# The first stage's start and end reordered, and depthwise taps of 16 rows in the last stage, in a two-layer convolution and attention kernel

### What is the reference?

```python
# layer 0
e = depthwise3x3(x + position, conv_w) + conv_b
xf = layernorm_over_channels(e) * ln_g + ln_b
q, k, v = relu(xf @ Wq.T), relu(xf @ Wk.T), xf @ Wv.T
out = (q @ (k.T @ v)) / clip(q . sum(k), 1e-6)        # per head
x = out @ proj_w.T + proj_b + x
# layer 1
q, k, v = conv1x1(W_qkv, x)
out_s = conv1x1(W_proj_s, softmax(q k^T * scale) v + depthwise3x3(v, W_dw))
out_f = conv1x1(W_proj_f, irfft2(rfft2(x) * rfft2(conv1x1(W_ff2, gelu(conv1x1(W_ff1, x))))))
y = x + out_s * sigmoid(conv1x1(W_gfs, out_f) + b_gfs) + out_f * sigmoid(conv1x1(W_gsf, out_s) + b_gsf)
```

### What was edited?

In the first stage the two weights `q0` and `k0` are loaded ahead of the image's second piece, the other eleven behind its fourth; the weights are transposed and copied in four groups, at steps 1, 6, 9 and 18, and what `prepare` derives is computed at step 26 and taken up after VectorE's last tap. ScalarE's lags for the squares, the normalisation and the scaling go from 7, 8, 9 to 5, 6, 7. The q of chunks 23 and later (before 25) is made after the loop, interleaved with the last k and context steps. In the last stage each VectorE tap covers two pieces, 16 rows, in one instruction. New semaphores are left out below, and so are blank and unchanged lines.

```diff
@@ -243,8 +243,8 @@
         def seeds(n): return (32, 34)[n % 2]
-        first_held, early_held = 25, 4
-        def xf(t): return 18 + t % 2 if t < first_held else (32, 33, 29, 31, 15, 18, 19)[t - first_held]
+        first_held, tail_held, early_held = 23, 4, 7
+        def xf(t): return 18 + t % 2 if t < first_held + 2 else (29, 31, 15, 32, 33, 34, 35)[t - first_held - 2]
         def k_t(t): return 20 + t % 2
@@ -333,6 +333,9 @@
+        def quad(slot):
+            return ring[:, slot:slot + 4, :].rearrange("p s n -> p (s n)").rearrange("p (r n) -> p r n", n=W)
+
@@ -542,10 +549,12 @@
         pieces_ahead = 8
-        n_setup, n_small = 1 + len(WEIGHTS), len(VECTORS) - 1 + 4
+        early_weights, group = 2, 4
+        n_setup, n_small = 1 + len(WEIGHTS) - early_weights, len(VECTORS) - 1 + 4
         nat = plane_b[:, H - len(WEIGHTS):H, :]
-        turned_weights = bank[:, 3:7, :].rearrange("p a (k n) -> p (a k) n", n=128)
+        turned_early = bank[:, 3, :].rearrange("p (k n) -> p k n", n=128)
+        turned_group = bank[:, 7, :].rearrange("p (k n) -> p k n", n=128)
@@ -561,14 +570,17 @@
             sp.dma_start(squares[:, 0:2, :], squares_d[:, 0:2, :]).then_inc(squares_in, 16)
+            for i in range(early_weights):
+                sp.dma_start(nat[:, i, :], w[WEIGHTS[i]]).then_inc(early_loads, 16)
             load_piece(1)
-            sp.wait_ge(x_in[1], 16)
-            for i, name in enumerate(WEIGHTS):
-                sp.dma_start(nat[:, i, :], w[name]).then_inc(loads, 16)
+            load_piece(2)
+            moved(sp, placed, 0)
+            load_piece(3)
+            for i in range(early_weights, len(WEIGHTS)):
+                sp.dma_start(nat[:, i, :], w[WEIGHTS[i]]).then_inc(loads, 16)
             sp.dma_start(squares[:, 2:, :], squares_d[:, 2:, :]).then_inc(loads, 16)
-            for n in range(2, pieces_ahead):
-                if n > 2:
-                    moved(sp, placed, n - 3)
+            for n in range(4, pieces_ahead):
+                moved(sp, placed, n - 3)
                 load_piece(n)
@@ -651,22 +663,33 @@
+            def turn_some(first, last, to):
+
+                for i in range(first, last):
+                    ins = nc.tensor.transpose(to[:, i - first, :], nat[:, i, :], square("ident"))
+                ins.then_inc(weights_turned, 1)
+
...
-                if t != 1:
+                if t == 1:
+                    pe.wait_ge(early_loads, 16 * early_weights)
+                    turn_some(0, early_weights, turned_early)
+                if t == 6:
+                    pe.wait_ge(loads, 16 * n_setup)
+                    turn_some(early_weights, early_weights + group, turned_group)
+                if t == 9:
+                    pe.wait_ge(weights_set, 2)
+                    turn_some(early_weights + group, early_weights + 2 * group, turned_group)
+                if t == 18:
+                    pe.wait_ge(lows_set, 1)
+                    turn_some(early_weights + 2 * group, len(WEIGHTS), turned_group)
+
+            def prepare(t):
+
+                if t != 26:
                     return
-                pe.wait_ge(loads, 16 * n_setup)
                 pe.wait_ge(small_loads, 16 * n_small)
-                for i in range(len(WEIGHTS)):
-                    last = nc.tensor.transpose(bank[:, 3 + i // 4, (i % 4) * 128:(i % 4 + 1) * 128],
-                                               nat[:, i, :], square("ident"))
-                last.then_inc(pe_ready, 1)
-
-            def prepare(t):
-
-                if t != 5:
-                    return
-                pe.wait_ge(dve_ready, 2)
+                pe.wait_ge(lows_set, 2)
                 mm(bank[:, 7, 256:257], head_of[:, :], scale8[:, :], start=True, stop=True)
@@ -693,6 +716,8 @@
                     done(pe, scaled, t, 1)
+                else:
+                    pe.wait_ge(prepared_taken, 1)
                 for k in range(4):
@@ -701,7 +726,7 @@
                 if t == 0:
-                    pe.wait_ge(dve_ready, 2)
+                    pe.wait_ge(weights_set, 1)
                 done(pe, scaled, t)
@@ -722,16 +747,25 @@
-            skewed([(2, last_two_at_once(turn_normed)), (0, center), (0, turn_weights), (0, prepare), (3, add_context), (2, last_two_at_once(make_k)),
-                    (2, before(first_held, make_q))])
+            skewed([(2, before(STEPS - 2, turn_normed)), (0, center), (0, turn_weights), (0, prepare), (3, before(STEPS - 2, add_context)),
+                    (2, before(STEPS - 2, make_k)), (2, before(first_held, make_q))])
+            turn_normed(STEPS - 2)
             make_q(first_held)
+            make_k(STEPS - 2)
+            turn_normed(STEPS - 1)
+            make_q(first_held + 1)
+            make_k(STEPS - 1)
+            add_context(STEPS - 2)
+            make_q(first_held + 2)
+            add_context(STEPS - 1)
+            make_q(first_held + 3)
             pe.wait_ge(small_dve, 1)
             nc.tensor.transpose(bank[:, 6, 0:128], ctx_x[:, :], square("ident")).then_inc(small_pe, 1)
-            make_q(first_held + 1)
+            make_q(first_held + 4)
             pe.wait_ge(small_dve, 2)
             mm(bank[:, 6, 0:128], ctx_t[:, :], weight("v0"), start=True, stop=True).then_inc(small_pe, 1)
-            make_q(first_held + 2)
-            make_q(first_held + 3)
+            make_q(first_held + 5)
+            make_q(first_held + 6)
             pe.wait_ge(small_dve, 3)
@@ -983,13 +1017,13 @@
                 done(act, normed, t)
-                if t < first_held:
+                if t < first_held + 2:
                     done(act, k_made, t, 2)
                     done(act, q_made, t, 2)
-                else:
-                    done(act, k_made, first_held - 1)
-                    done(act, q_made, first_held - 1)
-                    pair_done(act, conv0, STEPS - 4)
+                if t >= STEPS - 4:
+                    pair_done(act, conv0, STEPS - 4 if t < STEPS - 2 else STEPS - 2)
+                if t == 0:
+                    act.wait_ge(small_loads, 16 * n_small)
                 op(flat(xf(t)), bank[:, turned_bank(t), :], ACT.Identity, bias=vector("ln_b"), scale=vector("ln_g")).then_inc(scaled, 1)
@@ -1006,16 +1040,28 @@
-                if t:
-                    return
-                act.wait_ge(pe_ready, 1)
-                op(weights[:, :, :], turned_weights[:, 0:len(WHOLE) + 1, :], ACT.Copy).then_inc(weights_set, 1)
-                op(weights_high[:, 1:, :], turned_weights[:, len(WHOLE) + 1:len(WEIGHTS), :], ACT.Copy
-                   ).then_inc(weights_set, 1)
-
-            skewed([(9, scale_shift), (8, normalize), (7, square_up), (7, keep_weights), (2, make_seed),
-                    (9, finish_k), (9, before(first_held, finish_q))])
-            for t in range(first_held, first_held + early_held):
+                if t == 0:
+                    act.wait_ge(weights_turned, 1)
+                    op(weights[:, 0:early_weights, :], turned_early[:, 0:early_weights, :], ACT.Copy).then_inc(weights_set, 1)
+                if t == 6:
+                    act.wait_ge(weights_turned, 2)
+                    op(weights[:, early_weights:early_weights + group, :], turned_group, ACT.Copy).then_inc(weights_set, 1)
+                if t == 9:
+                    act.wait_ge(weights_turned, 3)
+                    op(weights[:, early_weights + group:, :], turned_group[:, 0:group - 1, :], ACT.Copy)
+                    op(weights_high[:, 1, :], turned_group[:, group - 1, :], ACT.Copy).then_inc(weights_set, 1)
+                if t == 18:
+                    act.wait_ge(weights_turned, 4)
+                    op(weights_high[:, 2:, :], turned_group[:, 0:3, :], ACT.Copy).then_inc(weights_set, 1)
+
+            skewed([(7, before(STEPS - 1, scale_shift)), (6, normalize), (5, square_up), (5, keep_weights), (2, make_seed),
+                    (7, before(STEPS - 2, finish_k)), (7, before(first_held, finish_q))])
+            finish_q(first_held)
+            finish_k(STEPS - 2)
+            scale_shift(STEPS - 1)
+            finish_q(first_held + 1)
+            finish_k(STEPS - 1)
+            for t in range(first_held + 2, first_held + early_held):
                 finish_q(t)
@@ -1219,21 +1265,27 @@
-                if t == 3:
+                if t == 16:
+                    dve.wait_ge(weights_set, 3)
+                    v.tensor_tensor(weights_low[:, 1, :], turned_group[:, group - 1, :], weights_high[:, 1, :].bitcast(F32),
+                                    ALU.subtract).then_inc(lows_set, 1)
+                if t == 24:
                     dve.wait_ge(small_loads, 16 * n_small)
                     v.tensor_copy(ctx_x[:, :], vector("ln_b").broadcast_to([128, 128]))
-                    dve.wait_ge(weights_set, 2)
-                    v.tensor_tensor(weights_low[:, 1:, :], turned_weights[:, len(WHOLE) + 1:len(WEIGHTS), :],
```

(54 more changed lines are left out.)

### What did one profiled run look like?

How to read it: one execution, slowest core, us unless ns; L and a number is a source line. 1 busy time by engine, 2 the same in 40 slices (tenths; PEclk the granted TensorE clock), 3 DMA queues, 4 the chain that set the end, 5 groups by cost and what they waited for, 6 DMA issues and landing times.

```text
span 735.9 us, 15257 instructions; the slowest of 8 cores (726.1 to 735.9 us)
## 1 busy us (share of the span) xinstructions
PE 661.5 (90%) x4093; PEld 547.2 (74%) x4093; DVE 559.8 (76%) x826; ACT 509.7 (69%) x1198; POOL 244.4 (33%) x308
## 2 busy tenths in 40 slices
PE   1387999999879999999998999999988999999995
PEld 1276889888757999999987888888874666656653
DVE  5486899987217777777663468999997899999976
ACT  1285899998726777777774788888884765675553
POOL 3011000000002445444540346677773133332332
PEclk9878999999979999999998999999999999999999
DMA  5888576313016766666631112111120187878888
GB/s 133 191 195 197 131 172 157 97 49 125 1 64 216 202 205 199 205 200 204 187 132 49 53 58 60 57 49 54 59 72 1 16 105 97 110 94 129 109 107 127
DMA packets 44434, 85.82 MB, mean 117 GB/s; under 512 B 5432, under 2 KB 7488, under 8 KB 44352
## 3 DMA queue, kind: packets, MB, share of 16 engines
q1 hardware_dynamic: 33120, 61.23, 26.9%
q0 software_dynamic: 10800, 23.02, 22.7%
q10 hardware_dynamic: 432, 0.59, 0.3%
HBM read 43.93 MB, written 40.89 MB: 115 GB/s over the span
## 4 chain that ended last, share of the span: by engine, by line
PE 58%; DVE 16%; issue 11%; ACT 9%; DMA 3%; SPq 1%; DVEq 1%; POOL 1%; ACTq 0%; POOLq 0%
PE bank L843 6%; DVE ring L1477 6%; PE bank L747 4%; PE bank L826 4%; PE bank L811 4%; PE bank L708 3%; PE bank L721 3%; PE bank L833 3%; DVE ring L1246 3%; PE bank L686 3%; PE bank L647 3%; PE bank L715 3%; PE bank L865 3%; PE bank L688 3%; PE bank L649 3%
## 5 line engine op out<-in xcount | busy, mean ns | idle before, releaser
L1477 DVE SCALAR_TENSOR_TENSOR ring<-plane_a,taps,ring 128x1016 f32<-128x1016 f32 (+1 forms) x112 | 146.4, 1313 | 5.2
L1246 DVE SCALAR_TENSOR_TENSOR ring<-plane_a,taps,ring 128x1016 f32<-128x1016 f32 (+1 forms) x105 | 131.6, 1275 | 6.2 <-DVE ring L1246 0.9
L1575 POOL TENSOR_TENSOR ring_r<-ring,ring_r 128x512 fp32r<-128x512 f32 x31 | 39.5, 1274 | 177.9 <-ACT ring_r L1037 101.3
L647 PE MATMUL bank<-ring_r,weights_high 128*128 128x512 f32 x160 | 83.2, 520 | 3.2 <-ACT ring L1043 1.5
L1456 DVE TENSOR_TENSOR ring<-ring,bank 128x260 f32<-128x260 f32 x128 | 45.9, 417 | 37.0 <-ACT ring L1095 36.8
L686 PE MATMUL bank<-ring,plane_a 128*128 128x128 f32 x256 | 53.0, 291 | 21.4 <-DVE ring L1264 17.8
L843 PE MATMUL bank<-ring,squares 128*128 128x260 f32 x256 | 63.4, 391 | 0.4 <-DVE ring L1456 0.4
L649 PE MATMUL bank<-ring_r,weights_high 128*128 128x512 f32 x160 | 62.9, 393 | 0.0
L648 PE MATMUL bank<-ring_r,weights_low 128*128 128x512 f32 x160 | 62.5, 391 | 0.0
L1623 POOL DMA_DIRECT2D out<-ring x28 | 24.1, 861 | 106.6 <-DVE ring L1534 87.8
L1142 ACT ACTIVATE ring<-bank,vectors 128x512 f32<-128x512 f32 x32 | 22.0, 687 | 54.1 <-DVE ring L1523 54.0
(11 more groups left out here) (164 smaller groups left out, 1756.0 us busy)
## 6 DMA issues: line engine op xcount, KB each, us to landing
out<-ring POOLq DMA_DIRECT2D x58, 256.0 KB, 5.1
out<-ring SPq DMA_DIRECT2D x33, 256.0 KB, 2.6
q_scratch<-ring SPq DMA_DIRECT2D x32, 256.0 KB, 2.3
ring<-q_scratch SPq DMA_DIRECT2D x32, 256.0 KB, 3.7
ring<-in_x SPq DMA_DIRECT2D x32, 256.0 KB, 3.8
v_scratch<-ring SPq DMA_DIRECT2D x32, 256.0 KB, 2.6
plane_a<-v_scratch SPq DMA_DIRECT2D x32, 256.0 KB, 2.5
plane_a<-in_x SPq DMA_DIRECT2D x14, 512.0 KB, 4.8
```

What stands on the lines that cost most here:

```text
L647: mm(out, left[0], right[1], start=True, stop=False)
L1246: v.scalar_tensor_tensor(out=whole_of(parts(n), own[m]), in0=tap_rows(n, own[m]), scalar=taps0[:, own[m]:own[m] + 1], in1=whole_of(parts(n ...
L1477: v.scalar_tensor_tensor(out=held, in0=tap_rows(n, own[m]), scalar=taps1[:, own[m]:own[m] + 1], in1=held, op0=ALU.mult, op1=ALU.add).then_ ...
```

### How fast was the old version?

| | before |
|---|---|
| median time of the runs | 736.33 us |
| profiled execution, its own time | 737.48 us |
| span of its slowest core (core 7) | 735.9 us |
| spans of the eight cores | 726.1 to 735.9 us |
| granted TensorE clock of core 7, mean | 0.966 |
| busy: PE, VectorE, ScalarE, GpSimd | 661.5, 559.8, 509.7, 244.4 us |
| 50 to 80 us: PE, VectorE, ScalarE busy of 30 | 25.3, 19.5, 20.7 us |
| 80 to 110 us: the same | 30.0, 27.5, 28.5 us |
| 640 to 680 us: the same, of 40 | 38.5, 38.9, 22.7 us |

### Did it help?

Run time went up by 5.7%.

The changed kernel takes 777.98 us, the median of 11 runs (774.71 to 782.25), against 736.93 us for the kernel before on the same chips. The ratio is 1.057 with a 95% interval of 1.054 to 1.060: it is slower by about 41 us. The profiled execution spans 773.8 us on its slowest core, core 6.

A forecast was written before the change was run, and what follows sets the result against it. The prediction took the kernel as bound stage by stage: PE in the first stage once it runs, VectorE in the last. It summed 736.3 - 9 - 3 - 4 = 720 us, range 711 to 731.

The forecast's parts named there:

- The start and end of the first stage, 9 + 3 us forecast as gain: First stage: removing start waits gains 9 us of 8.4 + 6.2; freer last scaling and shorter lags gain 3 us at its end.
- With the shorter lags I count 4 us: First stage's end: scaling no longer waits 3.0 us; with shorter lags 4 us gained, less one for the held q.
- ScalarE's squares stand behind a seed: First stage's start: squares behind a seed waiting up to 12.5 us for piece 2 make VectorE wait 8.4 us.
- The last stage, 7 us less 3, 4 us forecast: Last stage, VectorE the limit: merging 70 taps into 35 saves 7 us, less 3 us once, so 4 us remain.
- a wait for two seeds: Last stage: the first merged tap must wait for two seeds, costing about 3 us once.
- the rest was an estimate: Last stage: at least 0.1 us of a tap's 1.28 us is paid per instruction; 0.2 us taken as estimate.
- PE's 4.85 as forecast: Last stage: PE alone runs a step in 4.85 us, which caps the merging gain near 7 us; VectorE's step costs 5.1 us.
- The strongest case against: Image and position transfers limit the start, uneven merged taps make PE wait: about 5 us gained, 731 us; within 2%, chance 0.41.
- A slower kernel: Whole kernel: the outcome of a slower time after the change, given a chance of 0.02.

### Why was the prediction wrong?

The forecast was 720 us, from 711 to 731, and 777.98 us were measured (1.057 times the kernel before). The main cause is the shortening of ScalarE's lags from 7, 8, 9 to 5, 6, 7 steps. It closed a ring between ScalarE, VectorE and PE in the first stage. With only these lags put back the kernel took 716.96 us (ratio 0.973); with each one step longer, 715.9 us; and with the lags left short but the seed moved to the front of ScalarE's step, 718.46 us. All three undo the loss of 41 us and leave a gain of 18 to 21.

Point by point:

- **The start and end of the first stage, 9 + 3 us forecast as gain.** The forecast was that earlier pieces, a late preparation and a freer last scaling take waits away. That was right, and the size too small; not all the waits went. With the whole change but the lags at 7, 8, 9, VectorE's wait of 6.2 us for the prepared matrices is gone, PE's wait for the first normalisation is 5.8 us instead of 9.9, and PE is busy 30.0 of 30 us between 50 and 80 us, where it was 25.3. The second stage starts 18.4 us earlier, 11.5 of them gained up to ScalarE's last seed and 6.9 behind it. Which part of the reordering gave how much is not shown.
- **"With the shorter lags I count 4 us".** This is the step that failed: the forecast counted the shorter lags as a gain of 4 us at the stage's end and put their effect on the middle of the stage at nothing. They cost the 41 us and the gain of 18 to 21 us as well, about 60 us. The lags were judged by how soon the first chunk and the last get through, and not by what they do to the order in the steady middle. In the steady middle an engine executes its list in order, and the seed of a piece, issued in the same step as the squares, waits for them. The lag decides whose squares these are. With 5 they belong to the second chunk of the piece two before, whose last tap VectorE issues behind the tap that waits for the previous seed. A turn of two chunks took 14.0 us on average, where PE alone needs 9.7, and VectorE waited 65.0 us for seeds. The prediction did read that "ScalarE's squares stand behind a seed" at the start, but not the same question the other way round: behind which squares does the seed stand.
- **The clock, not in the prediction at all.** In each turn PE waits about 3 us for the last tap. In five of the seven turns from 80 to 170 us the centring behind the wait then runs, wholly or in part, at 0.43 us a pair of matmuls instead of 0.22, the lower of the two clock levels (1.2 instead of 2.4 GHz); the granted clock is 0.89 in this stretch, and was 1.00. The ring thus lengthens itself: its turn contains the slowed PE step. The two turns at full clock took 13.0 and 13.3 us, the five others 14.1 to 15.6. With the gaps filled by spare transposes the clock stayed at 1.00, a turn took 12.8 us on average instead of 14.0, and the kernel's ratio fell from 1.057 to 1.032. So about 19 of the 41 us are the clock's (0.0254 x 737), and they exist only because of the ring. The Trainium skill, page "TensorE: Matmul & The Clock Gate", section "HAM oscillation — how this bites in real kernels", describes this pattern: gaps in PE's work bring the low clock back, and a loop with a gap in every round pays for it in every round. The trace agrees that such gaps bring the low clock back (0.89 against 1.00), but here two rounds of seven escaped it.
- **The last stage, 7 us less 3, 4 us forecast.** The forecast was that 35 merged taps save 0.2 us each and that a wait for two seeds costs 3 us once. With only the merged taps put into the kernel before, it took 735.61 us, ratio 0.9999 (0.9974 to 1.0023): the gain of 4 us was nothing. The trace had shown only 0.08 us of it (a tap of 1.28 us against twice the 0.60 us of an operation on half as many elements); the rest was an estimate, and it came true. The sizes of the terms held: a merged tap takes 2.329 us instead of 2 x 1.274, and the wait for the second seed is 2.4 us. What was missing is that the two pieces of a merged tap end together. Behind the last tap PE then has four projections left instead of two, at 4.9 us each; the taps end 10.8 us sooner and the work behind them is 9.9 us longer. To end so soon the taps come more densely, 2.8 taps' work a step instead of 2.6, so that a step with taps takes 5.03 us and not PE's 4.85 as forecast (before 5.06). The saving per instruction itself, 0.22 us a pair, is what the Trainium skill, page "VectorE: DVE Perf Modes", section "The TRN2 errata — SBUF-src ops pay a fixed extra latency per instruction", leads to expect: one large operation pays a fixed part once. From the two durations, 2.329 - 1.274 = 1.055 us go with 1,016 elements and 0.22 us with the instruction, so the trace agrees.
- **The side of the bet.** The strongest case against was put at 731 us, with transfers as the limit at the start. They weren't: with the lags put back the DMA share from 50 to 80 us rose to 0.95, and PE was still full. A slower kernel got a chance of 0.02, since a ring wasn't looked for.

### What carries over to other kernels?

In software-pipelined lists with lags, write out for one steady step which chunk each entry works on, and follow every wait once around: if an item waits, through other engines, for its own predecessor of the last turn, compare the length of that turn with the busiest engine's time. A shorter lag shortens the ends of a stage by a step or two and can lengthen each of its turns; the place of an entry within a step counts as much as its lag. Merging two units of work into one instruction also merges their ends, so count what then stands behind the last one.

### What did the runs show of the hardware that was not expected?

A gap of 2.97 us before an even chunk's centring, in one turn of the ring, was followed by PE work at the lower clock for some 5 us (the eight pairs of centring matmuls, then the context product in 1.72 us instead of 0.89); other gaps, of 2.73 and 2.83 us, were followed by work at the full clock. Filling these gaps with 24 transposes of no use, 2.6 us of work, made the whole kernel about 19 us faster. In the first stage of the kernel before, the granted clock was 0.72 from 20 to 50 us, where PE waited too, and 1.00 from 80 to 170 us. The granted clock of a stretch does not show every slow matmul: in the changed kernel it reads 1.00 from 20 to 50 us, though the two centrings that start there at 22.52 and 36.68 us run at 0.43 us a pair.
